# Two graph layers: destination ranges taken behind the fourth batch of x, destination tables copied during the fourth batch

### What is the reference?

```python
edge_index = jnp.stack([src, dst])
h = jnp.maximum(_layernorm(x, axis=-1), 0.0)
# layer 0: m = edge_attr_64 @ weight_edge + h[src]; agg = segment_sum(m, dst)
#          out = relu((agg * clip(deg, 1) ** -0.5) @ weight + bias)
x = x + _L0_gnn_ref(h, edge_attr_64, src, dst, 12500, L0_gnn_weight, L0_gnn_weight_edge, L0_gnn_bias)
h = jnp.maximum(_layernorm(x, axis=-1), 0.0)
# layer 1: weighted graph convolution with self loops and degrees from edge_weight
x = x + _L1_gnn_ref(h, edge_index, edge_weight, L1_gnn_W, L1_gnn_b)
return x
```

### Which lines change?

VectorE runs `windows` after batch four (index 3) and its scale and shift, in place of after batch one, and `first_dst` after the statistics of batch five, in place of batch three. ScalarE normalizes the third batch in one piece and copies the eight tables between blocks of the fourth, where it copied them between blocks of the third. The square root for the ring rows (`qx`) comes after the fourth batch, in place of in its middle. No operation is added or removed.

```diff
                 sqrt0(g)
                 norm_rows(g - 1, range(CUTS[g - 1], CUTS[g]))
             sqrt0(NBT - 2)
-            blocks = range(CUTS[NBT - 3], CUTS[NBT - 2])
+            norm_rows(NBT - 3, range(CUTS[NBT - 3], CUTS[NBT - 2]))
+            blocks = range(CUTS[NBT - 2], CUTS[NBT - 1])
             head = len(blocks) - 2 * K * LB
-            norm_rows(NBT - 3, blocks[0:head])
+            norm_rows(NBT - 2, blocks[0:head])
             for n in range(2 * K):
                 table(n)
-                norm_rows(NBT - 3, blocks[head + n * LB:head + (n + 1) * LB])
+                norm_rows(NBT - 2, blocks[head + n * LB:head + (n + 1) * LB])
             sqrt0(NBT - 1)
-            blocks = range(CUTS[NBT - 2], CUTS[NBT - 1])
-            norm_rows(NBT - 2, blocks[0:2 * G])
             act.wait_ge(vx_ok, 1)
             act.activation(half(qx, 0), half(vx, 0), ACT.Sqrt).then_inc(sqrt_x_ok, 1)
-            norm_rows(NBT - 2, blocks[2 * G:])
...
-                if g == 2:
+                if g == NBT - 1:
                     first_dst()
                 if 0 < g < NBT - 1:
                     affine0(g - 1)
                 dve.wait_ge(st_ok, CUTS[g + 1])
                 variance(link, stats0[:, CUTS[g]:CUTS[g + 1], :], batch(v0, g), batch(u0, g), batch(r0, g),
                          batch(shift0, g)).then_inc(var_ok, 1)
-                if g == 0:
-                    windows()
                 if g == NBT - 2:
                     affine0(g)
+                    windows()
             ring_norm(0)
             affine0(NBT - 1)
```

### Where does the old version spend its time?

How to read it: one execution, slowest core, us unless ns; L and a number is a source line. 1 busy time by engine, 2 the same in 40 slices (tenths; PEclk the granted TensorE clock), 3 DMA queues, 4 the chain that set the end, 5 groups by cost and what they waited for, 6 DMA issues and landing times.

```text
span 3159.5 us, 64608 instructions
## 1 busy us (share of the span) xinstructions
PE 2157.0 (68%) x14634; PEld 1803.5 (57%) x14635; DVE 1719.6 (54%) x6179; ACT 938.3 (30%) x2634; POOL 2241.3 (71%) x2373
## 2 busy tenths in 40 slices
PE   0367887788788877776763667777777677854544
PEld 0355775667566657666763446655665466654543
DVE  5577446545644564455444775576557655643433
ACT  2611221222122213222221764445344443400000
POOL 6666777777777777666747766777777777777776
PEclk9889998999999998666665888888889888855555
DMA  5432664566456646434432214533544245433322
GB/s 162 113 88 82 171 173 115 143 168 170 110 153 170 165 112 175 120 113 116 117 93 60 63 48 132 134 85 102 133 134 117 78 127 133 126 99 83 100 65 73
DMA packets 526009, 372.80 MB, mean 118 GB/s; under 512 B 129432, under 2 KB 485142, under 8 KB 525602
## 3 DMA queue, kind: packets, MB, share of 16 engines
q1 hardware_dynamic: 386278, 182.23, 21.9%
q0 software_dynamic: 74496, 152.52, 17.7%
q10 hardware_dynamic: 64828, 33.67, 3.6%
HBM read 342.55 MB, written 25.67 MB: 117 GB/s over the span
## 4 chain that ended last, share of the span: by engine, by line
PE 38%; issue 19%; DVE 16%; POOL 11%; DVEq 9%; DMA 4%; ACT 2%; ACTq 1%; SPq 0%; POOLq 0%
PE bank L1550 13%; PE bank L1662 12%; POOL ring L636 10%; PE bank L1638 7%; DVEq L1429 3%; DVE work L1360 2%; DMA work<-h_table 2%; DVE work L1363 2%; DVE win_a L1379 2%; DVE SS L1061 2%; PE bank L1643 2%; DVE agg L1069 1%; PE bank L1582 1%; DVE agg L1370 1%; PE bank L1592 1%
## 5 line engine op out<-in xcount | busy, mean ns | idle before, releaser
L636 POOL DMA_INDIRECT ring<-g_table,idx x1164 | 1104.4, 949 | 407.4 <-issue 345.8
L636 POOL DMA_INDIRECT ring<-h_table,idx x1124 | 1067.4, 950 | 457.0 <-issue 313.5
L1550 PEld LDWEIGHTS bank<-SS,ring 128*128 128x128 f32 x4656 | 789.9, 237 | 390.4 <-issue 244.8
L1550 PE MATMUL bank<-SS,ring 128*128 128x72 f32 x4656 | 810.6, 317 | 287.0 <-DMA ring<-g_table,idx 174.7
L1069 DVE TENSOR_TENSOR agg<-agg,bank 128x72 f32 x873 | 173.2, 225 | 797.4 <-PE bank L1550 746.6
L1638 PE MATMUL bank<-work,agg 128*128 128x490 bf16 (+1 forms) x1230 | 361.0, 419 | 278.3 <-DVE work L1360 228.6
L858 ACT ACTIVATE agg<-agg 128x128 bf16<-128x128 bf16 x1230 | 394.8, 390 | 348.3 <-DVE agg L1370 300.1
L1379 DVE TENSOR_TENSOR win_a<-win_a,bank 128x490 f32 (+1 forms) x716 | 451.6, 631 | 84.1 <-PE bank L1638 78.6
L1662 PE MATMUL bank<-win_a,work 128*128 128x118 f32 x3528 | 453.0, 285 | 18.5 <-DMA work<-h_table 18.3
L1662 PEld LDWEIGHTS bank<-win_a,work 128*128 128x128 f32 x3528 | 426.9, 198 | 23.4 <-DMA work<-h_table 21.9
L1360 DVE TENSOR_SCALAR work<-work 128x490 bf16<-128x490 f16 (+1 forms) x820 | 287.6, 357 | 194.6 <-issue 182.4
(11 more groups left out here) (202 smaller groups left out, 1526.1 us busy)
## 6 DMA issues: line engine op xcount, KB each, us to landing
work<-h_table SPq DMA_DIRECT2D x171, 320.0 KB
work<-g_table SPq DMA_DIRECT2D x171, 320.0 KB
ef<-in_edge_attr SPq DMA_DIRECT2D x390, 128.0 KB
ring<-g_table,idx POOLq DMA_INDIRECT x1164
ring<-h_table,idx POOLq DMA_INDIRECT x1124
x_table<-work ACTq DMA_DIRECT2D x14, 448.0 KB
g_table<-work ACTq DMA_DIRECT2D x14, 448.0 KB, 2.8
work<-x_table ACTq DMA_DIRECT2D x14, 448.0 KB
```

The lines of the kernel that those rows point to most:

```text
L636: pool.indirect_dma_start(ring[0:rows, u, k * D:(k + 1) * D], None, table[:, :], bass.IndirectOffsetOnAxis(ap=idx[0:rows, par, u, k:k + 1] ...
L1550: last = mm(to, left, tiles[0:rows, k, :], start=(k == 0), stop=(k == K - 1))
```

### How long did it take before?

| | before |
|---|---|
| median of 3 runs | 3172.04 us (3168.65 to 3178.9) |
| time of the profiled execution | 3161.33 us |
| its span | 3159.5 us |
| busy: PE, weight load, VectorE, ScalarE, GpSimd | 68%, 57%, 54%, 30%, 71% |
| longest shares of the chain that ended last | PE 38%, issue 19%, VectorE 16%, GpSimd 11% |

### Faster or slower?

New time over old: 0.9915, so faster.

| | before | after |
|---|---|---|
| median, 4 runs each | 3170.35 us (3165.07 to 3178.9) | 3144.51 us (3140.46 to 3147.84) |
| ratio after/before | | 0.9915, 95% interval 0.989 to 0.9941 |
| time of the profiled execution, its span | 3161.33, 3159.5 us | 3140.46, 3138.6 us |
| GpSimd's first gather from h starts | 116.72 us | 95.77 us |
| from there to the end of the span | 3042.8 us | 3042.8 us |

The kernel became faster by 25.8 us in the medians; the interval of the ratio is worth 18.7 to 34.9 us (3170.35 times 1 - 0.9941 and 1 - 0.989). In the two profiled executions the gain is 20.9 us of span, and the first gather from h comes 20.95 us sooner: the whole difference is there before the edges begin.

The account below looks back on a forecast made before the run. The prediction took GpSimd's way to its first gather from h as the bound: clearing ends at 63.1 + 20.1 = 83.2 us, before 110.0; about 26 us gained and passed on by the edges, giving 3146 us, range 3137 to 3158.

Parts of the forecast that it names:

- VectorE's stand for the destination rows: VectorE before batch two of x: stands 25.9 us for destination rows, so ScalarE's ReLUs start only at 52 us and stores are late.
- the edges follow in one chain and shift by as much: Edge stage after the first gather from h: one chain that should start and end earlier by the 26 us counted before it.
- mostly paced by GpSimd's gathers: Edge stage: the chain's pace was said to be set mostly by GpSimd's gathers; no size given.
- The sum of 26 us: Way to first gather from h: 26 us counted, one to two given back, one to two won in the first chunks.
- Batch four done near 41 us and the tables copied near 62, in place of 83: VectorE and ScalarE: last x load issued by 35.2 us, batch four near 41, ranges near 52, tables (about 9 us) near 62.
- almost unbroken: GpSimd's clearing and ReLUs on the last five blocks: 20.1 us nearly without waits from 63.1, ending at 83.2 us, before 110.0.
- a wait for the last store: GpSimd, before the first gather from h: one to two us of the gain given back to this wait.
- One to two us won in the first ten chunks: First chunks of edges: one to two us gained because ScalarE's ring ReLUs no longer hold the first ten chunks back.
- over by about 86 us: ScalarE's ReLUs on the ring rows: claimed finished by about 86 us, no longer holding back the first ten chunks.

### Why was the prediction right, and where its sum was off?

**The main cause.** The prediction named VectorE's stand for the destination rows as what makes the first gather from h late, and that is what the runs show. VectorE takes its work in the order of its queue. Before, it stood 25.9 us for the destination rows (10.8 to 36.7 us) with the ranges (smallest and largest destination of each row, `windows`) next in its queue and the x batches behind them. It took batch two's statistics at 46.90 us; after the change it took them at 18.54 us, as soon as that x had landed. What follows from the statistics was late with them: ReLUs, stores of h, the clearing on GpSimd. With the ranges behind batch four VectorE takes each batch as it lands, while the rows still load. GpSimd's waits for stores fell from 26.8 to 2.4 us and its first gather from h, the normalized table, moved from 116.72 to 95.77 us, which is the gain of 20.9 us in the profiled executions. With only batches two to five of x held back, so that the rows land sooner, and the order of VectorE's work as before, the wait was 10.6 us, the first gather came at 101.12 us and the kernel took 3151.92 us beside 3165.41 before. So it is the idle stand, not the ranges' own work, that had cost most of the time (15.6 of 20.95 us in the traces).

**What each half of the change is worth.** With only VectorE's order changed the kernel was 13.3 us faster (3152.09 beside 3165.41 us) and the first gather at 103.26 us. With only ScalarE's order changed (tables between blocks of batch four) there was no measurable difference (3167.09 us, ratio 1.0001). ScalarE's half pays only on top of VectorE's: once the ranges come late, tables copied in the middle of batch three hold that batch: ScalarE waited 8.2 us there and GpSimd 12.34 us for the batch's store. Moving them into batch four brings the first gather from 103.26 to 95.77 us, 7.5 us more in the traces.

**That the edges follow in one chain and shift by as much: held.** First gathers 13.5, 15.6 and 20.95 us sooner went with medians 13.3, 13.5 and 25.8 us lower. Their intervals are 5 to 16, 5 to 16 and 18.7 to 34.9 us, so the rough size is confirmed, not the match to a few tenths; beside the median of 25 runs of before, 3165.41 us, the last would be 20.9 us. A head start of 1.25 us could not be told from none. That the edges are "mostly paced by GpSimd's gathers" is not what the page before shows: in the chain that ended last GpSimd has 11% and TensorE 38%. The shift did not need it.

**The sum of 26 us was some 5 us too high for the trace.** The forecast of 3146 us met the measured 3144.51, and its 26 us the 25.8 of the medians, but the profiled executions show 20.9 us, so the agreement is closer than the reasoning deserves. Two terms failed:

- Batch four done near 41 us and the tables copied near 62, in place of 83. The last tables were copied at 71.15 us, 9 us later. Batch four's statistics could start only at 39.22 us and took 5.51, which is 3.7 us of it. The rest is a step that the sum left out: it put the tables 10 us behind the ranges, but ScalarE comes to them only behind its 40 ReLUs of batches three and four, which start when batch four's square root is done (47.25 us) and last 15.48 us. The ranges, begun at 48.82 us, took 10.3 us as before (10.5 in the forecast), and TensorE then waited 1.7 us for ScalarE to take the first columns.
- GpSimd's clearing and ReLUs "almost unbroken", with one to two us given back to a wait for the last store. That wait was 1.12 us, as forecast, but 1.23 us for batch three's store and 3.94 us for batch five's scale came on top, 6.3 us in all. The scale waits for a square root that stands behind the tables in ScalarE's queue and ran at 71.80 us: the table term again, one step later. GpSimd's own work was 20.0 us where 20.1 was forecast, and the last clearing ended at 89.11 us in place of 83.2.

**One to two us won in the first ten chunks: wrong.** From the first one-hot build to the end of the tenth addition they took 134.58 - 111.89 = 22.7 us before and 113.69 - 90.95 = 22.7 us after. The forecast had ScalarE's ReLUs on the ring rows (the gathered raw x of the first ten chunks) over by about 86 us; the last ended at 108.92. It was not a late start that held them. From the fifth chunk on they stand in ScalarE's queue behind copies of edge attributes, which wait for earlier chunks to be added. Timeline of ScalarE after the change:

```profile
95.00 0.42 ACT L757 ACTIVATE es<-ef 128x256 f32<-128x256 f32 x1 [3.95 <-DVE agg L1066]
95.32 0.19 ACT L759 ACTIVATE es<-w_tab 128x4 f32<-128x4 f32 x1
95.42 1.63 ACT L845 ACTIVATE ring<-ring,work 128x128 f32<-128x128 f32 x4
```

ScalarE was idle for 3.95 us here with ring rows still to normalize, so a head start does not shorten this stretch.

### What carries over to other kernels?

Where an engine with an in-order queue waits long for a load, ask what stands behind the wait that has its data already, and put that first. Then follow the moved work to its consumers: in the traces the later ranges were worth 13.5 us of head start alone and 21 once the tables that need them had moved as well, while the tables' move alone was worth nothing that could be measured. Here a head start was kept only as far as the next queue let it through, so write down for each engine what precedes the step, not only when its data is ready.

### What was not expected of the hardware?

A small operation of VectorE was held up by GpSimd's clearing. After the change, timeline of VectorE:

```profile
70.19 0.18 DVE L953 TENSOR_SCALAR work<-work 128x20 f32<-128x20 f32 x1
...
79.39 6.17 DVE L953 TENSOR_SCALAR work<-work 128x20 f32<-128x20 f32 x1
79.47 6.09 DVE L954 TENSOR_TENSOR work<-work 128x20 f32<-128x20 f32 x1
85.60 0.18 DVE L955 SCALAR_TENSOR_TENSOR work<-work 128x20 f32<-128x20 f32 x1
```

On the ring's first half this tensor_scalar took 0.18 us, on the second 6.17. The second ended at 85.56 us, as GpSimd's row of back-to-back memsets, 77.67 to 85.52 us, gave out. Before the change another tensor_scalar of that shape, ten lines further on, met the same row of memsets; it took 2.81 us and ended at 106.31 us, the memsets at 106.28 us:

```profile
103.50 2.81 DVE L965 TENSOR_SCALAR work<-work 128x20 f32<-128x20 f32 x1
```

The Trainium skill, "SBUF — State Buffer", section "Who interferes with whom", says that a VectorE operation in a two-port mode and GpSimd share a port pair that whoever starts first holds for the whole instruction, the other being blocked. The trace agrees that one blocks the other; that it is this pair is not shown by it. In these two rows VectorE did not get in between two memsets of 0.5 to 0.8 us each, but waited for the whole row. It is not always so: in GpSimd's next row of three memsets after the change, 86.64 to 89.11 us, a tensor_scalar of the same shape was done at 87.52, with the row still running:

```profile
86.80 0.72 DVE L963 TENSOR_SCALAR work<-work 128x20 f32<-128x20 f32 x1
```

It cost nothing here: the ring's scale was done by 88.3 us and GpSimd's last clearing ended at 89.11 us. What decides who gets in was not tried.
